# Time mixing in a four-sublayer block: the residual joins the shift product on TensorE

### What does this kernel compute?

```python
# x: (8, 256, 256) float32
xs = pad(x, one step in time)[:, :-1]
k = (x * tm_k + xs * (1 - tm_k)) @ Wk.T          # v and r in the same way, r through a sigmoid
wkv = recurrence over time(k, v)                 # three running values per channel
ln = (wkv - mu) * rsqrt(var + eps) * ln_g + ln_b
out = (r * ln) @ Wo.T
x = x + out
```

### What was edited?

The step `add_shift` goes from VectorE to ScalarE. TensorE first multiplies the identity by the two residual tiles into bank 7 and then accumulates the shift product onto that; ScalarE copies the sum from bank 7 over the two residual tiles. The place of the step in the schedule and all semaphores stay.

```diff
                 for s in range(S):
+                    to = bank(7)[:, s * D:(s + 1) * D]
+                    pe.matmul(to, m.ident[:], m.x_res[:, S * b + s, :], start=True, stop=False)
                     for eb in range(EB):
-                        last = pe.matmul(bank(7)[:, s * D:(s + 1) * D], s1[:, b % 2, eb, s * P:(s + 1) * P],
-                                         r.wo_shift[:, eb, :], start=(eb == 0), stop=(eb == EB - 1))
+                        last = pe.matmul(to, s1[:, b % 2, eb, s * P:(s + 1) * P], r.wo_shift[:, eb, :],
+                                         start=False, stop=(eb == EB - 1))
                 last.then_inc(done["shifted"], 1)
...
+            def add_shift(self, b):
+                act.wait_ge(done["shifted"], b + 1)
+                act.activation(m.x_res[:, S * b:S * b + S, :], bank(7).rearrange("p (s c) -> p s c", s=S),
+                               ACT.Copy).then_inc(done["shift_added"], 1)
+
...
-            def add_shift(self, b):
-                dve.wait_ge(done["shifted"], b + 1)
-                two = m.x_res[:, S * b:S * b + S, :]
-                dve.tensor_tensor(two, two, bank(7).rearrange("p (s c) -> p s c", s=S), ALU.add).then_inc(done["shift_added"], 1)
```

### What does the profiler show before the change?

The page is one execution under the profiler, slowest core; times in us unless marked ns, Lnnn a source line. Parts: engine busy times, 40 slices in busy tenths (PEclk is TensorE's granted clock), DMA queues, the critical chain, the costliest instruction groups (busy, mean ns, idle before and its releaser), DMA issues. The chain is left out here.

```text
span 760.7 us, 13622 instructions
## 1 busy us (share of the span) xinstructions
PE 649.6 (85%) x4281; PEld 538.0 (71%) x4281; DVE 532.6 (70%) x1103; ACT 337.8 (44%) x715; POOL 332.3 (44%) x312
## 2 busy tenths in 40 slices
PE   4889999859998999999993799999956639999960
PEld 2556666538887888888883688888846628888850
DVE  4678888947685455544442589999876677888847
ACT  1567777625602333333332465554423703555430
POOL 6886775110014444433213255665331026777530
PEclk9799999988999999999997799999966558999995
DMA  6800000003002411111103941000002003333229
GB/s 216 297 1 2 2 1 2 1 4 111 1 6 65 112 53 53 56 51 55 43 28 107 365 158 65 0 1 1 0 0 99 15 21 91 102 102 98 85 67 314
DMA packets 37185, 54.22 MB, mean 71 GB/s; under 512 B 6645, under 2 KB 28919, under 8 KB 36983
## 3 DMA queue, kind: packets, MB, share of 16 engines
q1 hardware_dynamic: 27832, 31.78, 12.5%
q0 software_dynamic: 7104, 19.41, 8.1%
q10 hardware_dynamic: 2176, 2.10, 0.9%
HBM read 37.28 MB, written 15.99 MB: 70 GB/s over the span
## 5 line engine op out<-in xcount | busy, mean ns | idle before, releaser
L1761 PE MATMUL banks<-r_xt,r_w_mixed 128*128 128x256 f32 x384 | 87.1, 387 | 1.4 <-ACT r_xt L1829 1.4
L1761 PEld LDWEIGHTS banks<-r_xt,r_w_mixed 128*128 128x128 f32 x384 | 73.6, 193 | 12.5 <-ACT r_xt L1829 2.1
L1472 DVE SCALAR_TENSOR_TENSOR f0x_s<-f0x_th,banks 128x512 f32<-128x512 f32 x35 | 24.1, 687 | 83.2 <-ACT f0x_th L1431 83.2
L1332 POOL DMA_INDIRECT f_y<-f0x_yout,f_slot_of x35 | 34.5, 985 | 99.6 <-ACT f0x_yout L1447 99.6
L1319 POOL DMA_INDIRECT f0x_xg<-f_xn,f_token_of x35 | 35.9, 1026 | 68.3 <-DVE f_slot_of L934 54.0
L1319 POOL DMA_INDIRECT f1x_xg<-f_xn,f_token_of x39 | 39.3, 1009 | 52.6 <-DVE f1k_total L944 41.1
L1431 ACT ACTIVATE f0x_th<-banks 128x512 f32<-128x512 f32 x35 | 21.0, 600 | 86.8 <-PE banks L1383 86.8
L573 DVE TENSOR_REDUCE a_ssum<-a_e 128x6 f32<-128x1536 f32 x32 | 55.9, 1748 | 2.5 <-ACT a_e L459 2.5
L1383 PE MATMUL banks<-f_w_hi,f0x_xt_hi 128*128 x140 | 55.4, 396 | 0.9 <-ACT f0x_xt_hi L1422 0.9
L1383 PE MATMUL banks<-f_w_lo,f0x_xt_hi 128*128 x140 | 55.6, 397 | 0.0
L1383 PE MATMUL banks<-f_w_hi,f0x_xt_lo 128*128 x140 | 55.2, 394 | 0.0
(11 more groups left out here) (340 smaller groups left out, 1875.8 us busy)
## 6 DMA issues: line engine op xcount, KB each, us to landing
f_w_lo<-in_f_w13T SPq DMA_DIRECT2D x4, 2048.0 KB, 11.4
r_y<-f_y SPq DMA_DIRECT2D x16, 256.0 KB, 5.6
f_w_lo<-in_f_w2T SPq DMA_DIRECT2D x4, 512.0 KB, 14.6
f_xn<-f0r_xn SPq DMA_DIRECT2D x8, 256.0 KB
f_b<-in_f_b SPq DMA_DIRECT2D x1, 2048.0 KB, 10.0
f_w_lo<-in_f_w2T SPq DMA_DIRECT2D x2, 1024.0 KB, 11.7
f_xn<-f1r_xn SPq DMA_DIRECT2D x8, 256.0 KB
f1c_y<-f_y SPq DMA_DIRECT2D x8, 256.0 KB, 7.2
```

What stands on the lines that cost most here:

```text
L1332: pool.indirect_dma_start(k.y_dram, bass.IndirectOffsetOnAxis(ap=k.slot_of[:, done:done + 1], axis=0), yout[:, done % YB, :], None).then_i ...
L1472: dve.scalar_tensor_tensor(out=s1[:, t % 2, :], in0=th[:, t % 2, :], scalar=1.0, in1=glu_part, op0=ALU.add, op1=ALU.mult).then_inc(s1_done, 1)
L1761: last = pe.matmul(bank(1 + kind)[:, eb * T:(eb + 1) * T], r.w_mixed[:, kind, j // KB, j % KB, eb * P:(eb + 1) * P], xt[:, b % 2, j % KB, ...
```

### What were the times without the change?

| what | value |
|---|---|
| time, median of 3 runs | 761.62 us (761.31 to 762.02) |
| profiled execution: time, span | 762.45 us, 760.7 us |
| mean granted TensorE clock | 0.911 |
| PE busy over the span | 649.6 us (85%) |
| DVE busy | 532.6 us (70%) |
| ACT busy | 337.8 us (44%) |
| POOL busy | 332.3 us (44%) |
| stretch 488 to 505 us: PE, DVE, ACT, POOL busy | 17.00, 16.03, 9.27, 9.94 us of 17.00 |
| stretch 556 to 571 us: PE, DVE busy; granted clock | 6.21, 10.33 us of 15.00; 0.54 |

### What did the forecast say?

The prediction took TensorE to bound the kernel in the middle of time mixing. Its terms 5.2 - 0.7 + 1.2 gave +5.7 us, some 767.3 us, lowered to 767.0 us for possible slack, 8 times in 10 between 764.8 and 768.9 us.

### What happened to the run time?

Change in run time: +0.62%.

| | before | changed |
|---|---|---|
| time, median of 10 runs | 762.14 us (760.94 to 764.22) | 767.45 us (765.21 to 768.74) |
| ratio to before | | 1.0062, 95% interval 1.0048 to 1.0077 |
| profiled execution: span | 760.7 us | 767.3 us |
| mean granted TensorE clock | 0.911 | 0.917 |
| PE, DVE, ACT, POOL busy | 649.6, 532.6, 337.8, 332.3 us | 657.7, 528.4, 342.3, 331.0 us |

A forecast was written before the change was run, and what follows sets the result against it.

The forecast's parts named there:

- main term: Shift products of sequences 0 to 5: four added float32 records cost 0.86 us each sequence, paid in full, 5.2 us.
- direction: Whole kernel: slower by over 0.2%, chance 0.92; within 0.2% 0.05; faster by over 0.2% 0.03.
- -0.7: From the gate of sequence 6 on, VectorE sets the pace and its missing sum gives back about 0.7 us.
- +1.2 us: Last output: four more records ahead of projection and variance product cost 1.5 us, or 0.86 us at restored clock, say 1.2.
- 0.3 us of slack per sequence: Time mixing: TensorE may hide up to 0.3 us per sequence in its modelled ends, so slightly less, 767.0 us.
- TensorE bounds: Middle of time mixing: TensorE bounds the kernel, busy for all 17.00 us at full clock; VectorE for 16.03 us.
- the tie through the square: Middle of time mixing: VectorE's gate follows ScalarE's square by 0.08 us, which waited for TensorE's centring product; VectorE follows TensorE.
- strongest rival: Time mixing: VectorE's own instructions pace; up to seven sums of 0.68 us go, near 757 us; faster by over 0.2%: 0.03.

### Why was the prediction right, and where it was not?

The main cause: the two identity products per sequence lengthen TensorE's loop at full clock. Added alone to the kernel before, with the sum left on VectorE, the kernel took 1.0057 times as long (17.75 instead of 16.90 us per sequence); the move of the sum to ScalarE alone cost and gave nothing (1.0005 times, 16.90 us). The forecast of 767.0 us met 767.45 us; as a change it was 5.4 us on the 761.62 us known then, and 4.7 us (3.7 to 5.9 us) were measured. Its main term and direction were right by their mechanism. Two smaller terms, -0.7 and +1.2 us, were wrong and left only 0.5 us together, which was luck. The 0.3 us of slack per sequence that TensorE might hide was not there: 0.85 of 0.86 us were paid.

1. *Four more records of 0.215 us, 0.86 us per sequence, for six sequences, 5.2 us.* Right: 0.85 us and 5.01 us were measured. Of the six steps the first grew by 0.74 us, the others by 0.84 to 0.86 us.

2. *TensorE bounds, because it is busy for all of the 17.00 us.* The direction was right and the reason incomplete. With half of the shift product left out, four records less, TensorE's busy time in the same stretch was 16.39 us and the sequence still took 16.90 us. The pace is set by a loop as well: centring product, square on ScalarE, gate on VectorE, projection, variance product, large products, transposes, centring. The shift product runs beside square and gate. Behind the centring product there is a slot of 1.72 us until the projection can start, which its eight records just fill. Products within the slot are free (identity products beside half a shift product: 0.9998 times before, 16.90 us per sequence), beyond it each one is paid in full. The prediction saw the tie through the square, and not that it closed a loop as long as TensorE's own.

3. *VectorE's missing sum gives back 0.7 us once no products follow.* Wrong: from the centring of sequence 6 to that of sequence 7 it is 15.49 us before and 15.50 us after, and 15.50 us with the move alone. The sum stood in time that VectorE would otherwise have spent waiting for GpSimd's multiply. That stretch in the kernel before:

```profile
554.90 1.27 POOL L2015 TENSOR_TENSOR r_sc<-r_sc,r_vs 128x512 f32<-128x512 f32 x1 [7.38 <-ACT r_sc L1859]
...
555.13 1.07 DVE L1989 TENSOR_SCALAR var_eps<-mv 128x2 f32<-128x2 f32 x1
...
556.21 2.44 DVE L1932 TENSOR_TENSOR_SCAN r_ab<-r_sc 128x256 f32<-128x256 f32 x4
```

and in the kernel after:

```profile
561.09 0.17 DVE L1991 TENSOR_SCALAR var_eps<-mv 128x2 f32<-128x2 f32 x1
...
562.77 2.44 DVE L1939 TENSOR_TENSOR_SCAN r_ab<-r_sc 128x256 f32<-128x256 f32 x4 [1.51 <-POOL r_sc L2017]
```

Without the sum the scans of the recurrence wait for the multiply openly, 1.51 us, and start 6.91 us after the centring product (562.77 - 555.86 us), as before (556.21 - 549.30 us). In the middle of time mixing it is the same. The scans need GpSimd's multiply (L2015, in the changed kernel L2017), which needs ScalarE's exponential, which needs VectorE's subtraction. Timeline of the kernel before, mid time mixing, from that subtraction (L1919) to the scans (L1932):

```profile
502.27 1.22 DVE L1919 TENSOR_TENSOR r_less<-r_kt 128x1024 f32<-128x1024 f32 x1
...
504.65 1.27 POOL L2015 TENSOR_TENSOR r_sc<-r_sc,r_vs 128x512 f32<-128x512 f32 x1 [4.55 <-ACT r_sc L1859]
...
505.66 0.29 DVE L1887 TENSOR_SCALAR r_less_mean<-mv 128x2 f32<-128x2 f32 x1
...
506.28 2.44 DVE L1932 TENSOR_TENSOR_SCAN r_ab<-r_sc 128x256 f32<-128x256 f32 x4
```

and of the kernel after, without the sum, from L1926 to L1939:

```profile
506.27 1.22 DVE L1926 TENSOR_TENSOR r_less<-r_kt 128x1024 f32<-128x1024 f32 x1
...
508.65 1.27 POOL L2017 TENSOR_TENSOR r_sc<-r_sc,r_vs 128x512 f32<-128x512 f32 x1 [5.41 <-ACT r_sc L1861]
...
509.06 0.89 DVE L1894 TENSOR_SCALAR r_less_mean<-mv 128x2 f32<-128x2 f32 x1
...
510.28 2.44 DVE L1939 TENSOR_TENSOR_SCAN r_ab<-r_sc 128x256 f32<-128x256 f32 x4
```

506.28 - 502.27 = 4.01 us before, 510.28 - 506.27 = 4.01 us after. The sum had taken 0.60 us from its start to the start of the next instruction (504.00 to 504.60 us), and a tiny operation (L1887 before, L1894 after) has grown by as much: it lasts until GpSimd's multiply ends. Even without that the scans, which need the multiply, could not start before 509.92 us, 0.36 us sooner. In the middle even that would only have lengthened VectorE's wait ahead of its gate, 1.03 us in the changed kernel. The records of the tiny operation, in the kernel before and then in the kernel after (min/median/max ns):

```profile
L1887 DVE TENSOR_SCALAR r_less_mean<-mv x8: 168/286/294, 418.8 to 522.6; 128x2 f32<-128x2 f32 x8
```

```profile
L1894 DVE TENSOR_SCALAR r_less_mean<-mv x8: 169/880/886, 420.5 to 526.8; 128x2 f32<-128x2 f32 x8
```

0.286 us became 0.880 us, and 0.881 us with the move alone. In both kernels it ends when the multiply does, and so does L1989 in the first fence (555.13 + 1.07 = 556.20 us, the multiply 556.17 us), which takes 0.17 us where the multiply has not begun. So these operations seem to stand still while GpSimd works; no run took the multiply away to test it. The Trainium skill, SBUF — State Buffer, section "Who interferes with whom", states such a lock: an operation of VectorE of the `tensor_scalar` kind can take a port pair that it shares with GpSimd, and whoever comes second blocks until the other's instruction is done. The traces agree: 505.66 + 0.29 = 505.95 us against GpSimd's end at 504.65 + 1.27 = 505.92 us before, and 509.06 + 0.89 = 509.95 us against 508.65 + 1.27 = 509.92 us after.

4. *In the last output the four records cost 0.86 to 1.5 us, say 1.2 us.* Wrong in this pair: 12.55 us before, 12.52 us after. The eight records of before took 571.37 - 568.37 = 3.00 us. The timeline of the kernel after:

```profile
571.36 1.22 PE L1773 MATMUL banks<-r_wkv,r_cen_same 128*128 128x256 f32 x2 [8.51 <-DVE r_wkv L1956]
...
574.94 0.97 PE L1782 MATMUL banks<-x_res,ident 128*128 128x256 f32 x2
...
575.74 1.03 PE L1784 MATMUL banks<-r_wo_shift,r_s 128*128 128x256 f32 x4
...
577.90 1.89 PE L1793 MATMUL banks<-r_wo_gain,r_rw 128*128 128x256 f32 x8
```

Twelve records from 574.94 to 577.90 us take 2.96 us, as long as the eight of before, because the clock came back sooner. Before, by windows of the granted clock (length; busy and count of PE, PEld, DVE, ACT, POOL; clock; DMA):

```profile
570.00:571.00 1.00, 1.00 (x4) 0.74 (x3) 0.00 (x0) 0.00 (x0) 0.00 (x0) 0.53 0.00 0
571.00:572.00 1.00, 1.00 (x6) 0.89 (x5) 0.43 (x1) 0.00 (x0) 0.00 (x0) 1.00 0.06 16
```

and after:

```profile
575.00:576.00 1.00, 1.00 (x5) 0.84 (x4) 0.13 (x1) 0.60 (x1) 0.00 (x0) 0.66 0.00 0
576.00:577.00 1.00, 1.00 (x6) 0.90 (x5) 0.56 (x1) 0.00 (x0) 0.00 (x0) 1.00 0.00 0
```

TensorE started its last centring product at 564.79 us before and at 571.36 us after. The clock rose from 1.2 to 2.4 GHz some 6.1 us later in the one and some 4.3 us later in the other. With the identity products alone the twelve records took 3.06 us; eight records took 2.93 us with the move alone. The idle time ahead (8.51 us in the changed kernel, 9.36 us before) does not settle the moment: with half the shift product TensorE had been idle for 9.37 us, as long as before, and the clock rose some 2.8 us after the restart at 565.75 us (mean granted clock 0.50 up to 568.25 us, 0.68 in the half microsecond from there, 1.00 behind it). The Trainium skill, TensorE: Matmul & The Clock Gate, section "What's actually happening", says that the point of the rise varies from run to run with where the first product falls; that would fit, and then the term may cost something in other executions. That section of the Trainium skill puts this variation at 0.5 us either way; here the rise came 2.8 to 6.1 us after the restart at the same idle time, and the measurement decides.

5. *The strongest rival, VectorE's own instructions as pacer, 757 us.* It fell with the move alone: 763.4 us and 1.0005 times before (0.999 to 1.002). Where VectorE's chain did set the length, at the last sequence, the sum gave nothing either, by point 3. It stood close, though: with half of the shift product left out and the gate put ahead of the square, a sequence took 16.62 us, and of it VectorE waited only 0.59 us, for GpSimd.

The sum of the prediction was 5.2 - 0.7 + 1.2 = 5.7 us; the traces have 5.01 - 0.00 + 0.00 = 5.0 us, and the runs 4.7 us (3.7 to 5.9 us).

### What carries over to other kernels?

Work may be moved onto an engine only where it has idle time of its own; look for the slot between the product that others wait for and the one that waits for them, count in records what fits, and put nothing beyond it. Here a slot of eight records was full, and four more cost 0.85 us. A busy share of 100% does not tell which loop sets the pace: ask what the engine would wait for if one of its products were gone. And before an operation is taken off an engine, find the next thing on it that waits for another engine; if that wait ends no sooner, nothing is gained.

### What did the hardware show that was not expected?

- VectorE's operation on 128 x 2 elements in SBUF took 0.286 us behind a sum and 0.880 us without it: it then began earlier in GpSimd's multiply of 1.27 us, and ended with it in both cases.
- With half the shift product left out, a wait of 0.17 us on VectorE ahead of its gate multiply cost 0.28 us per sequence (16.90 us with it, 16.62 us with the gate put ahead of ScalarE's square): back-to-back records overlap by some 0.08 us, which the wait loses too, and the step from the gate to the subtraction was 0.03 us longer.
- With TensorE restarting at 1.2 GHz, twelve records took 2.96 and 3.06 us in two kernels and eight records 3.00, 2.93 and 2.90 us in three others: the moment at which the clock came back (some 4.3 and 4.5 us after the restart in the two, 6.1, 6.0 and 5.9 us in the three) outweighed four records.
